# Expert results: gated on the way out of PSUM and summed in memory by an accumulating scatter

### What is the reference?

```python
logits = _ln(xf, router_ln_scale, router_ln_bias) @ router_w.T + router_b
topw, topi = jax.lax.top_k(softmax(logits), 2)
topw = topw / jnp.sum(topw, axis=-1, keepdims=True)
gates = jnp.zeros((T, E)).at[jnp.arange(T)[:, None], topi].set(topw)
def expert(ls, lb, W1, B1, W2, B2):             # hidden width 512
    h = gelu(_ln(xf, ls, lb) @ W1.T + B1)
    return h @ W2.T + B2
ys = jax.vmap(expert)(...)
out = jnp.einsum('te,etd->td', gates, ys)
return x + attention_branch + out
```

### What was edited?

The two gates of each token travel with its sorted row. VectorE adds the bias into a new tile `YT`, and multiplies it by the gate into the scatter's buffer `YB`. TensorE's wait for a free PSUM tile is now on the bias. The scatter goes to one row per token and adds to what is there; the residual sum `ACC` has been stored to those rows before. GpSimd waits for all scatters of an expert before the first of the next. At the end four transfers copy the sum from memory to the output.

```diff
-XW = C + 2
+XW = C + 4
@@ SyncE
             sp.dma_start(XI, block_rows(0)).then_inc(xi_ready, 16)
+            for g in range(NG):
+                sl = slice(g * TG, (g + 1) * TG)
+                sp.wait_ge(ff_used, g + 1)
+                sp.dma_start(y_rows[:, sl, :], ACC[:, sl, :]).then_inc(acc_out, 16)
             with sp.Fori(0, blocks) as k:
...
-            for g in range(NG):
-                for j in range(TOP):
-                    src = y_dram[j * NTOK + g * GW:j * NTOK + (g + 1) * GW, :].rearrange("(t p) c -> p t c", p=P)
-                    sp.dma_start(YR[g][j], src).then_inc(y_in[g], 16)
-            for g in range(NG):
-                sp.wait_ge(out_ready, g + 1)
-                sp.dma_start(out_v[:, g * TG:(g + 1) * TG, :], ACC[:, g * TG:(g + 1) * TG, :]).then_inc(st_out, 16)
-            sp.wait_ge(st_out, 16 * NG)
+            for n in range(4):
+                toks = slice(n * NTOK // 4, (n + 1) * NTOK // 4)
+                sp.dma_start(out[toks, :].rearrange("(p t) c -> p (t c)", p=P),
+                             y_dram[toks, :].rearrange("(p t) c -> p (t c)", p=P)).then_inc(st_out, 16)
+            sp.wait_ge(st_out, 16 * 4)
@@ GpSimd
+            pool.wait_ge(rows_gated, 1)
             pool.wait_ge(xl_ready, 4)
...
-            with pool.Fori(0, blocks) as k:
+            pool.wait_ge(acc_out, 16 * NG)
+            for e in range(E):
                 for t in range(BT):
-                    pool.wait_ge(y_copied, k * BT + (t + 2))
-                    pool.sem_inc(y_seen, 1)
-                    pool.indirect_dma_start(y_dram, bass.IndirectOffsetOnAxis(ap=DSTI[:, t:t + 1], axis=0),
-                                            YB[t], None).then_inc(y_sent[t], 16)
+                    if e >= 1:
+                        pool.wait_ge(y_sent[t], ends[e] * 16 + 16)
+                        pool.sem_inc(y_seen, 1)
+                with pool.Fori(ends[e], ends[e + 1]) as k:
+                    for t in range(BT):
+                        pool.wait_ge(y_copied, k * BT + (t + 2))
+                        pool.sem_inc(y_seen, 1)
+                        pool.indirect_dma_start(y_dram, bass.IndirectOffsetOnAxis(ap=DSTI[:, t:t + 1], axis=0),
+                                                YB[t], None, compute_op=ALU.add).then_inc(y_sent[t], 16)
@@ TensorE
-                        pe.wait_ge(y_copied, k * BT + 1)
+                        pe.wait_ge(y_biased, k * BT + 1)
@@ VectorE, per block
-                    V.tensor_scalar(DST[:, :, 0], IDT[:, :, 1], float(e), float(NTOK), ALU.not_equal, ALU.mult)...
-                    V.tensor_tensor(DST[:, :, 1], DST[:, :, 0], IDT[:, :, 0], ALU.add)...
+                    dve.wait_ge(y_copied, k * BT + 1)
+                    V.scalar_tensor_tensor(out=GAT[:, :, 0], in0=IDT[:, :, 1], scalar=float(e), in1=IDT[:, :, 2],
+                                           op0=ALU.is_equal, op1=ALU.mult)...
+                    V.scalar_tensor_tensor(out=GAT[:, :, 1], in0=IDT[:, :, 1], scalar=float(e), in1=IDT[:, :, 3],
+                                           op0=ALU.not_equal, op1=ALU.mult)...
+                    V.tensor_copy(DST[:, :], IDT[:, :, 0])...
+                    V.tensor_tensor(GAT[:, :, 2], GAT[:, :, 0], GAT[:, :, 1], ALU.add)...
                     V.tensor_copy(IDT[:, :, :], IDN[:, :, :]).then_inc(idx_ready, 1)
                     for t in range(BT):
+                        dve.wait_ge(dn_ready, k * BT + (t + 2))
+                        V.tensor_tensor(YT[t], bank[5 + t][:, 0:P], B2R[:, e, :], ALU.add).then_inc(y_biased, 1)
                         dve.wait_ge(y_sent[t], k * 16 + 16)
-                        V.tensor_copy(DSTI[:, t:t + 1], DST[:, t:t + 1, 1]).then_inc(idx_ready, 1)
-                        dve.wait_ge(dn_ready, k * BT + (t + 2))
-                        V.tensor_tensor(YB[t], bank[5 + t][:, 0:P], B2R[:, e, :], ALU.add).then_inc(y_copied, 1)
+                        V.tensor_copy(DSTI[:, t:t + 1], DST[:, t:t + 1]).then_inc(idx_ready, 1)
+                        dve.wait_ge(y_biased, k * BT + (t + 2))
+                        V.tensor_scalar(YB[t], YT[t], GAT[:, t, 2:3], None, ALU.mult).then_inc(y_copied, 1)
-            for g in range(NG):
-                dve.wait_ge(y_in[g], 16 * TOP)
...
-                        last = V.scalar_tensor_tensor(out=ACC[:, n, :], in0=YR[g][j][:, t, :], scalar=G12[:, j, n:n + 1],
-                                                      in1=ACC[:, n, :], op0=ALU.mult, op1=ALU.add)
```

More of the change, by code:

```diff
@@ L101, in build @@
     xs_dram = nc.dram_tensor("x_sorted", [XTILES * P, XW], F32, kind="Internal").ap()
-    y_dram = nc.dram_tensor("y_by_choice", [PAD_ID + NTOK + XTILES * P, C], F32, kind="Internal").ap()
+    y_dram = nc.dram_tensor("y_sum", [PAD_ID + XTILES * P, C], F32, kind="Internal").ap()
+    y_rows = y_dram[0:NTOK, :].rearrange("(t p) c -> p t c", p=P)
     with ExitStack() as ctx:
@@ L314, in build @@
         YB = [BIG[:, o + P * i:o + P * i + P] for i in range(BT)]
[L316 to L320, removed]
+        IDT = sb("IDT", [P, BT, XW - C])
+        IDN = sb("IDN", [P, BT, XW - C])
+        GAT = sb("GAT", [P, BT, 3])
+        YT = [sb(f"YT{t}", [P, P])[:, :] for t in range(BT)]
+        DST = sb("DST", [P, BT])
         DSTI = sb("DSTI", [P, BT], I32)
@@ L336, in build @@
         xi_ready, xi_used, x_turned, xT_ready = sem("xi_ready"), sem("xi_used"), sem("x_turned"), sem("xT_ready")
-        idx_ready, y_copied, y_sent, y_in = sem("idx_ready"), sem("y_copied"), [sem(f"y_sent{t}") for t in range(BT)], [sem(f"y_in{g}") for g in range(NG)]
-        out_ready = sem("out_ready")
+        idx_ready, y_copied, y_sent = sem("idx_ready"), sem("y_copied"), [sem(f"y_sent{t}") for t in range(BT)]
+        acc_out = sem("acc_out")
+        rows_gated, y_biased = sem("rows_gated"), sem("y_biased")
         y_seen, loads_seen = sem("y_seen"), sem("loads_seen")
@@ L572, in _ @@
             pool.wait_ge(ends_ready, 1)
-            blocks = pool.value_load(BII[0:1, E - 1:E], min_val=E, max_val=NBLK)
+            ends = [0] + [pool.value_load(BII[0:1, e:e + 1], min_val=e + 1, max_val=NBLK) for e in range(E)]
             for t in range(BT):
-                pool.dma_start(y_dram[PAD_ID + NTOK + XTILES * P - 1 - t, 0:NT].unsqueeze(0), ONE[0:1, :]).then_inc(y_sent[t], 16)
-            with pool.Fori(0, blocks) as k:
+                pool.dma_start(y_dram[PAD_ID + XTILES * P - 1 - t, 0:NT].unsqueeze(0), ONE[0:1, :]).then_inc(y_sent[t], 16)
+            pool.wait_ge(acc_out, 16 * NG)
+            for e in range(E):
                 for t in range(BT):
-                    pool.wait_ge(y_copied, k * BT + (t + 2))
-                    pool.sem_inc(y_seen, 1)
-                    pool.indirect_dma_start(y_dram, bass.IndirectOffsetOnAxis(ap=DSTI[:, t:t + 1], axis=0),
-                                            YB[t], None).then_inc(y_sent[t], 16)
+                    if e >= 1:
[7 more added lines that the diff above has]
+                                                YB[t], None, compute_op=ALU.add).then_inc(y_sent[t], 16)
         @block.tensor
@@ L1536, in _ @@
             st.wait()
-            st(V.tensor_tensor(G12[:, 1, :], G12[:, 1, :], G12[:, 0, :], ALU.mult))
+            st(V.tensor_copy(XL[:, :, C + 2:C + 3], G12[:, 0, :].unsqueeze(2)))
+            V.tensor_tensor(XL[:, :, C + 3:C + 4], G12[:, 1, :].unsqueeze(2), G12[:, 0, :].unsqueeze(2), ALU.mult).then_inc(rows_gated, 1)
+            st.wait()
             dve.wait_ge(xl_ready, 4)
@@ L1670, in _ @@
             dve.sem_inc(y_copied, 1)
+            dve.sem_inc(y_biased, 1)
             dve.sem_inc(idx_ready, 1)
@@ L1677, in _ @@
                     dve.wait_ge(x_turned, k + 2)
-                    dve.wait_ge(idx_ready, k * (3 + BT) + 1)
+                    dve.wait_ge(idx_ready, k * (5 + BT) + 1)
                     V.tensor_copy(IDN[:, :, :], XI[:, :, C:XW]).then_inc(xi_used, 1)
@@ new lines, in _ @@
+                    V.scalar_tensor_tensor(out=GAT[:, :, 0], in0=IDT[:, :, 1], scalar=float(e), in1=IDT[:, :, 2],
+                                           op0=ALU.is_equal, op1=ALU.mult).then_inc(idx_ready, 1)
+                    V.scalar_tensor_tensor(out=GAT[:, :, 1], in0=IDT[:, :, 1], scalar=float(e), in1=IDT[:, :, 3],
+                                           op0=ALU.not_equal, op1=ALU.mult).then_inc(idx_ready, 1)
+                    V.tensor_copy(DST[:, :], IDT[:, :, 0]).then_inc(idx_ready, 1)
@@ L1688, in _ @@
+                    dve.wait_ge(idx_ready, k * (5 + BT) + 4)
+                    V.tensor_tensor(GAT[:, :, 2], GAT[:, :, 0], GAT[:, :, 1], ALU.add).then_inc(idx_ready, 1)
+                    dve.wait_ge(idx_ready, k * (5 + BT) + 5)
                     V.tensor_copy(IDT[:, :, :], IDN[:, :, :]).then_inc(idx_ready, 1)
                     for t in range(BT):
+                        dve.wait_ge(dn_ready, k * BT + (t + 2))
+                        V.tensor_tensor(YT[t], bank[5 + t][:, 0:P], B2R[:, e, :], ALU.add).then_inc(y_biased, 1)
```

(11 more changed lines are left out.)

### Where does the old version spend its time?

How to read it: one execution, slowest core, us unless ns; L and a number is a source line. 1 busy time by engine, 2 the same in 40 slices (tenths; PEclk the granted TensorE clock), 3 DMA queues, 4 the chain that set the end, 5 groups by cost and what they waited for, 6 DMA issues and landing times.

```text
span 813.5 us, 16957 instructions
## 1 busy us (share of the span) xinstructions
PE 655.8 (81%) x5410; PEld 456.7 (56%) x5410; DVE 548.4 (67%) x1541; ACT 454.7 (56%) x1212; POOL 418.0 (51%) x385
## 2 busy tenths in 40 slices
PE   1588776776748579999989999998999999999950
PEld 0345464773325345565545665654566689998950
DVE  6989963826776777888888787846555444444428
ACT  2543312681648488998988997974342244444420
POOL 4884100661377769987767766745000055454530
PEclk9888975555969879999999998999999999999985
DMA  8134000000014887448565430002000022222229
GB/s 278 36 110 108 17 27 0 0 1 7 18 39 162 230 194 133 68 74 109 78 88 86 65 51 2 2 2 104 1 1 1 20 66 68 75 68 66 67 86 271
DMA packets 77798, 58.56 MB, mean 72 GB/s; under 512 B 6688, under 2 KB 73760, under 8 KB 77472
## 3 DMA queue, kind: packets, MB, share of 16 engines
q1 hardware_dynamic: 73312, 48.69, 27.4%
q0 software_dynamic: 4416, 8.99, 3.5%
HBM read 34.82 MB, written 22.83 MB: 71 GB/s over the span
## 4 chain that ended last, share of the span: by engine, by line
PE 40%; DVE 25%; issue 11%; ACT 10%; POOL 7%; DMA 5%; SPq 1%; POOLq 0%; DVEq 0%; ACTq 0%
PE PS L938 6%; PE PS L930 6%; DVE PS L1593 5%; PE PS L909 4%; PE PS L872 3%; PE PS L873 3%; PE PS L634 2%; ACT SM L1110 2%; POOL SM L562 2%; PE PS L811 2%; DVE ACC L1699 2%; DVE NM L1595 2%; POOL x_sorted L534 2%; PE PS L801 2%; DMA y_by_choice<-BIG,DSTI 2%
## 5 line engine op out<-in xcount | busy, mean ns | idle before, releaser
L1110 ACT ACTIVATE SM<-PS,NM 128x128 f32<-128x128 f32 x512 | 156.1, 383 | 28.6 <-DVE NM L1595 27.8
L581 POOL DMA_INDIRECT y_by_choice<-BIG,DSTI x72 | 69.1, 959 | 154.4 <-DVE BIG L1693 139.2
L562 POOL TENSOR_TENSOR SM<-SM,M 128x512 f32<-128x512 f32 x86 | 109.6, 1277 | 41.5 <-ACT SM L1118 31.7
L1176 ACT ACTIVATE BIG<-PS,B1C 128x256 f32<-128x256 f32 x144 | 63.7, 473 | 80.0 <-PE PS L930 80.0
L1593 DVE COPY_PREDICATED PS<-M,PS 128x512 f32<-128x512 uint32 x120 | 82.8, 690 | 36.6 <-PE PS L801 36.3
L1595 DVE TENSOR_REDUCE NM<-PS 128x4 f32<-128x512 f32 x128 | 88.5, 691 | 4.4
L466 POOL TENSOR_TENSOR RS<-VE,MH 128x8 f32<-128x8 f32 (+1 forms) x25 | 41.3, 1657 | 96.5 <-DVE VE L1214 71.3
L811 PE MATMUL PS<-M,SM 128*128 128x128 f32 x512 | 86.8, 294 | 0.0
L534 POOL DMA_INDIRECT x_sorted<-BIG,PJI x64 | 65.1, 1017 | 39.9 <-DVE PJI L1530 23.4
L1118 ACT COPY SM<-PS 128x512 f32<-128x512 f32 x128 | 78.2, 611 | 4.1 <-PE PS L811 2.9
L938 PE MATMUL PS<-BIG 128*128 128x128 f32 x576 | 70.8, 276 | 1.5 <-DVE BIG L1693 1.5
(11 more groups left out here) (295 smaller groups left out, 1327.7 us busy)
## 6 DMA issues: line engine op xcount, KB each, us to landing
x_sorted<-SM SPq DMA_DIRECT2D x7, 715.0 KB, 5.4
BIG<-x_sorted SPq DMA_DIRECT2D x37, 130.0 KB, 2.2
BIG<-y_by_choice SPq DMA_DIRECT2D x16, 256.0 KB, 5.3
BIG<-k_parts SPq DMA_DIRECT2D x28, 144.0 KB
q_parts<-SM SPq DMA_DIRECT2D x8, 384.0 KB, 3.4
k_parts<-R SPq DMA_DIRECT2D x8, 384.0 KB, 3.4
BIG<-q_parts SPq DMA_DIRECT2D x32, 96.0 KB
BIG<-k_parts SPq DMA_DIRECT2D x32, 96.0 KB
```

The source lines that it names most:

```text
L562: nc.gpsimd.tensor_tensor(PC4[i % R3], PT4[i % R3], m2["maskcur"].unsqueeze(1).broadcast_to([P, HQ, P]), ALU.mult).then_inc(pc_ready, 1)
L581: pool.indirect_dma_start(y_dram, bass.IndirectOffsetOnAxis(ap=DSTI[:, t:t + 1], axis=0), YB[t], None).then_inc(y_sent[t], 16)
L1110: last = A(P4[i % R3][:, h, :], PSQ[i % 2][:, h, P:2 * P], ACT.Exp, bias=NM[:, i % 2, h:h + 1])
L1176: A(HE[:, f, :], bank[f][:, 0:BW], ACT.Gelu, bias=B1C[:, e * NF + f:e * NF + f + 1]).then_inc(act_ready, 1)
```

### What were the times without the change?

| | |
|---|---|
| time, median of 3 runs (lowest to highest) | 816.44 us (814.08 to 817.87) |
| the profiled execution's own time / its span | 815.29 us / 813.5 us |
| PE busy in the span | 655.8 us (81%) |
| DVE busy | 548.4 us (67%) |
| POOL busy | 418.0 us (51%) |
| scatters of results (L581) | 72, mean 959 ns on POOL |
| idle before the index cast (L1691), ended by a scatter's landing | 45.6 us |
| gated additions at the end (L1699) | 64, mean 348 ns |

### Did it help?

Change in run time: +3.6%.

The changed kernel took 844.98 us (median of 4 runs, 841.27 to 846.61), the kernel before 816.8 us in the same runs: a ratio of 1.0356, with a 95% interval of 1.0328 to 1.0383. It is slower by 28 us. The profiled execution took 841.27 us, its span is 839.0 us against 813.5 us.

What follows compares the result with a forecast made beforehand. TensorE was taken to bound the 36-block expert loop, with an almost equally long scatter loop without slack beside it. 816.4 - 14 (end) + 27 (blocks) + 4 (borders) + 1 (store) = 834 us, range 805 to 874.

Steps and rivals of the forecast that it cites:

- The end gets 14 us shorter: At the kernel's end: one 10 us copy replaces the 24.5 us stretch of read-back and gated additions, saving 14 us.
- A scatter lands 0.9 us later, because it must also read its destination: In the expert loop: reading the destination adds 0.9 us to each scatter, anywhere from 0.2 to 2.
- The old loop, 2.55 us of landing and 1.18 us of hand-over, has no slack beside TensorE's 3.74 us: In the expert loop: one tile's round from scatter to next scatter takes 3.73 us and has no spare time.
- The order of VectorE's work gives back 0.15 us: In each block: bias now precedes the wait for the landing, only cast and gate multiply follow, giving back about 0.15 us.
- A block gets 0.75 us longer, 27 us in all: In the expert loop: each block takes some 0.75 us longer, 27 us over 36 blocks.
- Seven borders of experts cost 4 us: Between experts: the waits at the seven boundaries cost some 4 us.
- The store of the first sum costs 1 us: Before the expert loop: storing the first sum ahead of the row loads costs about 1 us.

### Why was the prediction right?

The forecast was 834 us, slower, range 805 to 874; measured were 845 us. The main cause is the accumulating scatter: each tile's buffer is free only when its scatter has landed, this loop ran beside TensorE at almost TensorE's pace, and the adding made it the longer one. The changed kernel with nothing but a plain scatter in place of the adding one took 811.4 us, 34 us less; the old kernel with nothing but the adding (and zeros in its destination) took 844.1 us against 816.4 us.

- **The end gets 14 us shorter.** Right: from the last scatter to the end of the kernel it went from 26.9 to 12.9 us. With the plain scatter this gain shows, less what the borders and the store cost: 811.4 us is 0.64% below the kernel before.
- **A scatter lands 0.9 us later, because it must also read its destination.** The size was right, and the reason only in part. The shortest landings went from about 2.26 to 3.15 us. Of these 0.9 us, 0.59 us are GpSimd's: it is busy for 1550 ns with one scatter in place of 959, and the first data packet starts 0.57 to 0.58 us after it is done in both cases. The rest is the transfer: where no other transfer is in the way, 128 packets of 512 bytes take 0.77 us (median; 0.68 us in the fastest) in place of 0.34 us for 16 packets of 4 KB. Whether that is the reading or the smaller packets stays open. The queue that GpSimd feeds carried 12,480 packets instead of 4,416, or 112 more for each of the 72 scatters. The split is read from the traces; no run changed one part without the other. It fits the Trainium skill, page "DMA: Bandwidth & Descriptors", section "SWDGE vs HWDGE vs iDMA", where accumulation belongs to transfers issued from GpSimd alone, whose software computes the descriptors.
- **The old loop, 2.55 us of landing and 1.18 us of hand-over, has no slack beside TensorE's 3.74 us.** This step failed. With a pause in the old kernel (GpSimd fills an unused tile ahead of one tile's scatter) it took 826.7 us in place of 816.9 us: 0.68 us of longer hand-over lengthened the block by 0.39 us only, and the landing fell to 2.27 us. By the packets in the traces, about 0.3 us of the 2.55 us go with the next block's row load, which moved together with this scatter in the old kernel and ahead of it in the kernel with the pause.
- **The order of VectorE's work gives back 0.15 us.** It gave back 0.05: from the landing to the next issue it took 1.13 us in place of 1.18, since the gate multiply (0.28 us) takes as long as the bias did (0.29 us).
- **A block gets 0.75 us longer, 27 us in all.** Right in sum, and in part by luck, as errors offset each other. In a typical block of the changed kernel the landing grew from 2.55 to 3.31 us, by 0.76 us in place of 0.9: the old landing held 0.3 us of row load, and the new one was 0.16 us above its shortest. The hand-over gave back 0.05 us in place of 0.15. The mean interval between blocks rose from 3.84 to 4.58 us with the adding alone in the old kernel (26.8 us from first to last scatter), and to 4.59 us within an expert in the changed one.
- **Seven borders of experts cost 4 us.** Too low, and by the trace the larger part of the 11 us by which the forecast fell short. The intervals there are 6.19 us in place of 4.59, 11.2 us in all. The kernel without these waits, with each choice in a row of its own, took 835.9 us, 9 us less than the changed one. But its runs spread from 831 to 843 us, and in the slowest, the one that was profiled, the gain was only 1.7 us from first to last scatter, as more scatters met a row load. So the size in a given execution is not settled. With the plain scatter the borders cost 1.0 us each in place of 1.6. As the change is built, these waits are needed: the Trainium skill, page "DMA: Bandwidth & Descriptors", section "Rules for kernel authors", says to wait for the earlier transfer's semaphore before another one touches bytes that are being accumulated. No run here let two of them meet.
- **The store of the first sum costs 1 us.** It cost 2.5 us up to the first scatter: the row load waits behind the stores and takes 2.88 us (2.08 before), and the first block's down matmuls take 3.35 us (1.80 before), while TensorE's granted clock stood at the lower of its two levels, 1.2 GHz, from 650 to 652 us.

### What carries over to other kernels?

Work moved into a transfer is paid for at its issue and at its landing, so look first for who waits for that landing: with a single buffer for each tile, the buffer's round (issue, landing, refill, hand-over) is a limit like an engine's busy time. Two loops of equal length on a timeline don't show that both are tight: a landing read there holds whatever other transfer was in the way, here 0.3 of 2.55 us. Shortening the end gained 14 us, but it hangs on the adding: only because memory holds the sum is a plain copy enough at the end.

A second buffer for each tile, which would take the landing out of the round, was not tried. As an estimate from the changed kernel's rows, GpSimd alone would then need 2 x (1.55 + 0.31) = 3.72 us for a block (its two scatters, and a gap of 0.31 us as seen between two of them), about as much as TensorE's 3.74 us.

### What did the runs show of the hardware?

- An accumulating scatter of 128 rows of 512 bytes kept GpSimd for 1.55 us, a plain one 0.96 us, in every kernel here. Where no other transfer was in the way, its last data packet ended 2.88 us after its issue (median, changed kernel), that of a plain one 1.87 us (kernel before): 0.6 us of the difference lie on GpSimd and 0.4 us in the packets.
- A scatter landed late where a row load moved on the DMA engines together with it. In the kernel before, the last data packet of 31 scatters that met one ended 2.17 us after the issue (median), of the 41 others 1.87 us. In the changed kernel without waits at the borders it was 3.37 us for 33 and 2.89 us for 39. How close two scatters follow each other is not the reason: with a pause on GpSimd ahead of tile 1's scatter in the kernel before, tile 0 was issued 1.4 us behind tile 1 and its last packet ended after 1.87 us all the same.
- Ahead of the first block of the changed kernel TensorE stood idle for 1.45 us and, after 2 us of work, for 2.38 us (646.4 to 648.8). Its granted clock was then 0.50, the lower of its two levels (1.2 GHz), from 650 to 652 us, and 0.79 on average from 646 to 654 us. Before, after 1.35 and 0.26 us of idling, it stayed at 1.00 (2.4 GHz).
